# Attention lead-in by chunks with the keys split first, and two-chosen experts chunk by chunk, in an eight-stage layer stack

### What is the reference?

```python
def _L0_attn_a_ref(x, Wk, Wq, Wv, Wu, bu):
    keys = x @ jnp.triu(Wk).T
    queries = x @ jnp.tril(Wq).T
    values = x @ Wv.T
    ...                                  # 16 heads of 8
    dot = jnp.einsum('bqhs,bkhs->bhqk', queries, keys) * scale
    att = jax.nn.softmax(dot, axis=-1)
    out = jnp.einsum('bhqk,bkhs->bqhs', att, values).reshape(b, t, e)
    return out @ Wu.T + bu

def _L0_ffn_ref(x, w12, w3, gate_w):
    scores = jnp.einsum('btd,ed->bte', x, gate_w)
    topk_scores, topk_idx = jax.lax.top_k(scores, 2)
    topk_probs = jax.nn.softmax(topk_scores, axis=-1)
    total_probs = jnp.sum(jax.nn.one_hot(topk_idx, E) * topk_probs[..., None], axis=-2)
    h12 = jnp.einsum('btd,ehd->bteh', x, w12)
    hidden = jax.nn.silu(h12[..., :H]) * h12[..., H:]
    expert_out = jnp.einsum('bteh,edh->bted', hidden, w3)
    return jnp.sum(total_probs[..., None] * expert_out, axis=-2)

x = x + _L0_attn_a_ref(_layernorm(x), ...)
x = x + _L0_ffn_ref(_layernorm(x), ...)      # experts_top2 "e1"
x = x + _L0_attn_b_ref(_layernorm(x), ...)   # selective scan
x = x + _L0_ffn_ref(_layernorm(x), ...)      # experts_top2 "e2"
...                                          # four more stages, unchanged
```

### What does the change do?

x comes in four transfers of a chunk each and the first block no longer waits for them. The attention's norm works by chunk, with its root as a power on GpSimd; the keys of a chunk are projected before its queries and stay in PSUM for the split; the casts of the second parts move from VectorE to ScalarE. Of the queries chunk 0 is split with the keys, chunks 1 to 3 later, partly on GpSimd. Head 0's stacks are filled straight from the parts in SBUF, without DRAM. The values are projected between the first pass-1 units, the bias is added to x later, 12 matmuls on zeros are run ahead of the first transposes, and only five weights are issued at the start, the others after head 0's maxima are stored. A top-2 stage norms, transposes, scores and chooses chunk by chunk: those of chunk c+1 run between experts 3 and 7 of chunk c. It has no hardware loop, takes its root from GpSimd, and gets the two probabilities from a Tanh in place of an Exp. The point at which semaphores are cleared moves from ahead of stages 3 and 6 to ahead of stages 2 and 5 (counted from 0). Lines that are only taken away stand in the kernel above and are mostly left out here, as are new semaphores.

```diff
--- before.py
+++ after.py
+        bank, cols = self.core.ps[:, self.banks[c % len(self.banks)], :], slice(c * CH, (c + 1) * CH)
+        if self.high is not None:
+            nc.scalar.copy(self.high[:, cols], bank)
         nc.scalar.copy(self.outT[:, cols], bank).then_inc(self.T_ready, 1)
...
@@ -323,7 +324,9 @@
         xn, xnT = core.xn, core.xnT
-        ln = LayerNorm(core, ctx, "ln_a", core.x, xn, xnT)
+        ln = ChunkNorm(core, ctx, "ln_a", core.x, xn, xnT, (4, 5))
+        idle = sb("idle", [P, CH], BF16)
+        K_BANK, Q_BANK, V_BANK = (0, 1, 2, 3), (6, 4, 5, 6), (4, 5, 6, 4)
...
@@ -385,18 +402,37 @@
+        FIRST = 16 * sum(KTIMES)
+        EARLY = ("Wk0", "Wq0", "Wv0", "bu", "Wu0")
 
         @block.sync
         def _(sp):
-            core.load_weights(sp)
+            core.load_weights(sp, EARLY)
+
+            def place_q(p, group, cols):
+                for row in (p * HD, (3 + p) * HD, 5 * HD)[:NPART - p]:
+                    sp.dma_start(qst[0][row:row + HD, cols], parts[0:HD, 0, p, cols]).then_inc(q_low[group], 16)
+
+            for p, (k_part, q_part) in enumerate(((k_first, q_first), (k_second, q_second), (k_third, q0_third))):
+                sp.wait_ge(q_part, 1)
+                place_q(p, 0, slice(0, CH))
+                sp.wait_ge(k_part, NC_)
+                for i in range(KTIMES[p]):
+                    row = (sum(KTIMES[:p]) + i) * HD
+                    sp.dma_start(kst[0][row:row + HD, :], parts[0:HD, 1, p, :]).then_inc(k_low, 16)
+            for group, first, end in ((1, 1, 2), (2, 2, NC_)):
+                for p, (q_part, count) in enumerate(((q_first, end), (q_second, end), (q_third, end - 1))):
+                    sp.wait_ge(q_part, count)
+                    place_q(p, group, slice(first * CH, end * CH))
             for which, dram in enumerate((qd, kd)):
                 for p in range(NPART):
-                    if p == 0:
-                        sp.wait_ge(first_parts, NC_ * (which + 1))
-                    else:
-                        sp.wait_ge(split_done, 3 * NC_ * which + (p + 1) * NC_)
                     sp.dma_start(dram[:, p].rearrange("h s t -> h s t"),
                                  parts[:, which, p, :]).then_inc(parts_stored, 16)
+            sp.wait_ge(k_low, FIRST)
+            for landed in q_low:
+                sp.wait_ge(landed, FIRST)
+            for stacks in (qst, kst):
+                sp.dma_start(stacks[0][HALF:HALF + KROWS, :], stacks[0][0:KROWS, :]).then_inc(first_high, 16)
             sp.wait_ge(parts_stored, 16 * 2 * NPART)
             sp.wait_ge(ones_set, NBUF + 2)
 
@@ -429,9 +465,12 @@
                                  o_sb[32 * c:32 * c + VROWS, :]).then_inc(o_stored, 16)
 
             for head in range(NBUF):
-                load_stack(head, head)
+                if head:
+                    load_stack(head, head)
                 sp.dma_start(kst[head][HALF + KROWS:ROWS, :], ones[:]).then_inc(ones_placed, 16)
-            for head in range(NBUF - 1):
+            store_max(0, 0)
+            core.load_weights(sp, [name for name in w if name not in EARLY])
+            for head in range(1, NBUF - 1):
                 store_max(head, head)
             store_o(0)
             with sp.Fori(1, LOOPED) as j:
...
@@ -464,20 +503,28 @@
-            core.loaded(pool, "Wq0", "Wk0")
-            for name, sign in (("Wq0", 1), ("Wk0", -1)):
+            ln.set_power(pool)
+            ln.root(pool, 0)
+            for name, sign in (("Wk0", -1), ("Wq0", 1)):
+                core.loaded(pool, name)
                 nc.gpsimd.affine_select(out=w[name][:], in_=w[name][:], pattern=[[sign, P]], channel_multiplier=-sign,
                                         base=0, compare_op=ALU.is_ge, fill=0.0).then_inc(masked, 1)
+            for c in range(1, NC_):
+                ln.root(pool, c)
             nc.gpsimd.memset(ones[:], 1.0).then_inc(ones_set, 1)
             nc.gpsimd.memset(by_one[:], 1.0).then_inc(ones_set, 1)
             for par in range(NBUF):
                 nc.gpsimd.memset(v_head[par][:], 1.0).then_inc(ones_set, 1)
-
-            core.loaded(pool, "bu")
-            pool.wait_ge(ln.normed, NT)
-            for t in range(NT):
-                nc.gpsimd.tensor_tensor(core.x[:, t, :], core.x[:, t, :], w["bu"][:], ALU.add).then_inc(bias_added, 1)
-            pool.wait_ge(proj_used, 2 * NC_ + NC_)
+            for c in range(1, NC_):
+                cols = slice(c * CH, (c + 1) * CH)
+                pool.wait_ge(q_first, c + 1)
+                nc.gpsimd.tensor_tensor(whole[0][:, cols], whole[0][:, cols], parts[:, 0, 0, cols],
+                                        ALU.subtract).then_inc(q_rest, 1)
+                pool.wait_ge(q_second, c + 1)
+                nc.gpsimd.tensor_tensor(parts[:, 0, 2, cols], whole[0][:, cols], parts[:, 0, 1, cols],
+                                        ALU.subtract).then_inc(q_third, 1)
+
+            pool.wait_ge(v_copied, NC_)
...
                 nc.gpsimd.memset(a[:], 1.0).then_inc(cleared, 1)
+            core.loaded(pool, "bu")
+            pool.wait_ge(ln.normed, NT)
+            for t in range(NT):
+                nc.gpsimd.tensor_tensor(core.x[:, t, :], core.x[:, t, :], w["bu"][:], ALU.add).then_inc(bias_added, 1)
 
...
@@ -520,29 +571,44 @@
+            def find_k(c):
+                pe.wait_ge(ln.T_ready, c + 1)
+                nc.tensor.matmul(core.ps[:, K_BANK[c], :], w["Wk0"][:], xnT[:, c * CH:(c + 1) * CH],
+                                 start=True, stop=True).then_inc(k_found, 1)
+
+            def find_q(c):
+                nc.tensor.matmul(core.ps[:, Q_BANK[c], :], w["Wq0"][:], xnT[:, c * CH:(c + 1) * CH],
+                                 start=True, stop=True).then_inc(q_found, 1)
+
+            def find_v(g):
+                if g < NC_ - 1:
+                    pe.wait_ge(q_whole, g + 1)
+                else:
+                    pe.wait_ge(v_copied, 1)
+                for k in range(TPC):
+                    last = nc.tensor.matmul(core.ps[:, V_BANK[g], k * P:(k + 1) * P], tile_of(xnT, g * TPC + k),
+                                            w["Wv0"][:], start=True, stop=True)
+                last.then_inc(v_found, 1)
+
+            pe.wait_ge(idle_set, 1)
+            for _ in range(12):
+                nc.tensor.matmul(core.ps[:, 3, :], idle[:, 0:P], idle[:], start=True, stop=True)
+            pe.wait_ge(core.ident_in, 16)
+            ln.turn(pe, 0)
+            ln.turn(pe, 1)
             pe.wait_ge(masked, 2)
-            n = 0
-            for name in ("Wq0", "Wk0"):
-                for c in range(NC_):
-                    if name == "Wq0":
-                        pe.wait_ge(ln.T_ready, c + 1)
-                    if n >= 4:
-                        pe.wait_ge(proj_used, n - 3)
-                    nc.tensor.matmul(core.ps[:, 4 + n % 4, :], w[name][:], xnT[:, c * CH:(c + 1) * CH],
-                                     start=True, stop=True).then_inc(proj, 1)
-                    n += 1
-
+            find_k(0)
+            find_q(0)
+            for c in range(1, NC_):
+                if c + 1 < NC_:
+                    pe.wait_ge(ln.T_ready, c)
+                    ln.turn(pe, c + 1)
+                find_k(c)
+            find_q(1)
+            find_q(2)
+            pe.wait_ge(q_rest, 1)
+            find_q(3)
...
@@ -553,7 +619,14 @@
-                        pe.wait_ge(stacked[buf], j * STACK + STACK)
+                        if buf:
+                            pe.wait_ge(stacked[buf], j * STACK + STACK)
+                        elif first_body:
+                            pe.wait_ge(k_low, FIRST)
+                        else:
+                            pe.wait_ge(stacked[buf], j * STACK)
+                    if first_body and buf == 0 and u in (0, TPC, 2 * TPC) and b == 0 and r == 0:
+                        pe.wait_ge(q_low[u // TPC], FIRST)
+                        if first_body and m == 0:
+                            pe.wait_ge(first_high, 32)
                     pe.wait_ge(ones_placed, 16 * NBUF)
+                    pe.wait_ge(v_copied, NC_)
                 slot(0, gs, True, gs >= LAG_S, gs >= LAG_V)
+                if gs in range(2, 2 + NC_):
+                    find_v(gs - 2)
...
@@ -613,18 +691,55 @@
+            def first_k(c):
+                cols = slice(c * CH, (c + 1) * CH)
+                act.wait_ge(k_found, c + 1)
+                nc.scalar.copy(parts[:, 1, 0, cols], core.ps[:, K_BANK[c], :]).then_inc(k_first, 1)
+
+            def second_k(c):
+                cols = slice(c * CH, (c + 1) * CH)
+                act.wait_ge(k_rest, c + 1)
+                nc.scalar.copy(parts[:, 1, 1, cols], whole[1][:, cols]).then_inc(k_second, 1)
+
+            def first_q(c):
+                cols = slice(c * CH, (c + 1) * CH)
+                act.wait_ge(q_found, c + 1)
+                if c:
+                    nc.scalar.mul(whole[0][:, cols], core.ps[:, Q_BANK[c], :], SCALE).then_inc(q_whole, 1)
```

(287 more changed lines are left out.)

162 lines of the change are left out of this document (55 added, 107 removed).

### What did one profiled run look like?

How to read it: one execution, slowest core, us unless ns; L and a number is a source line. 1 busy time by engine, 2 the same in 40 slices (tenths; PEclk the granted TensorE clock), 3 DMA queues, 4 the chain that set the end, 5 groups by cost and what they waited for, 6 DMA issues and landing times. The chain is left out here.

```text
span 1859.7 us, 27986 instructions
## 1 busy us (share of the span) xinstructions
PE 1504.6 (81%) x8404; PEld 776.2 (42%) x8404; DVE 1450.8 (78%) x2457; ACT 898.7 (48%) x1698; POOL 356.7 (19%) x390
## 2 busy tenths in 40 slices
PE   3699998998989998599956566665999769886698
PEld 2011221221212211388842122222888558666586
DVE  5799998998989993565577999998655558579674
ACT  3068887887778888332227333333322332230221
POOL 4000000000000000000013666662000114323143
PEclk9589999999999999799979899988999879989699
DMA  7100010000000001000001222220000012200123
GB/s 262 48 2 22 24 36 25 22 22 22 22 23 22 28 17 47 7 1 1 0 0 26 68 63 62 73 62 12 1 1 0 1 47 71 68 1 1 46 68 94
DMA packets 39528, 65.92 MB, mean 35 GB/s; under 512 B 11471, under 2 KB 16287, under 8 KB 38680
## 3 DMA queue, kind: packets, MB, share of 16 engines
q1 hardware_dynamic: 39400, 64.29, 11.3%
HBM read 57.28 MB, written 6.88 MB: 35 GB/s over the span
## 5 line engine op out<-in xcount | busy, mean ns | idle before, releaser
L688 DVE TENSOR_REDUCE row_max<-ps 128x1 f32<-128x1024 f32 x512 | 602.0, 1220 | 59.9 <-PE ps L560 52.2
L636 ACT ACTIVATE probs<-ps 128x512 f32<-128x512 f32 x1024 | 529.6, 604 | 113.1 <-PE ps L573 112.8
L560 PE MATMUL ps<-k_stack,q_stack 48*128 48x512 bf16 x1024 | 326.6, 406 | 59.9 <-DMA k_stack<-k_parts_dram 21.4
L573 PE MATMUL ps<-q_stack,k_stack 51*128 51x512 bf16 x1024 | 341.4, 390 | 13.0 <-ACT probs L636 11.0
L590 PE MATMUL ps<-probs,v_head 128*16 128x512 f32 x2048 | 276.0, 606 | 0.5 <-issue 0.3
L560 PEld LDWEIGHTS ps<-k_stack,q_stack 48*128 48x128 bf16 x1024 | 72.6, 95 | 408.8 <-DVE row_max L688 358.1
L1137 PE MATMUL ps<-s_hc,ident 128*128 128x512 f32 x256 | 142.9, 645 | 98.9 <-DVE s_hc L1337 98.9
L1073 POOL TENSOR_TENSOR s_dbx<-s_dx_c,s_b_rows 128x512 f32<-128x512 f32 x128 | 163.7, 1302 | 96.8 <-DVE s_h L1328 59.1
L845 ACT ACTIVATE e_gate<-ps 128x512 f32<-128x512 f32 x128 | 76.1, 598 | 201.4 <-PE ps L220 196.2
L1328 DVE TENSOR_TENSOR_SCAN s_h<-ps,s_state,s_dbx 128x512 f32<-128x512 f32 x128 | 156.8, 1266 | 0.9 <-DVE x_res L1305 0.9
L874 DVE TENSOR_TENSOR e_hidden<-e_gate,ps 128x512 f32<-128x512 f32 x128 | 87.6, 687 | 60.1 <-ACT e_gate L845 51.5
(11 more groups left out here) (344 smaller groups left out, 1989.0 us busy)
## 6 DMA issues: line engine op xcount, KB each, us to landing
s_b_rows<-s_b_dram SPq DMA_DIRECT2D x64, 256.0 KB, 3.1
m_spread<-m_probs_dram SPq DMA_DIRECT2D x128, 128.0 KB, 3.0
q_stack<-q_parts_dram SPq DMA_DIRECT2D x32, 96.0 KB
k_stack<-k_parts_dram SPq DMA_DIRECT2D x32, 96.0 KB
w_w<-w_dram SPq DMA_DIRECT2D x1, 2048.0 KB, 8.5
q_stack<-q_parts_dram SPq DMA_DIRECT2D x32, 64.0 KB
k_stack<-k_parts_dram SPq DMA_DIRECT2D x32, 64.0 KB
o_dram<-o_sb SPq DMA_DIRECT2D x64, 32.0 KB
```

The costliest lines, as they stand in the source:

```text
L560: last = nc.tensor.matmul(core.ps[:, 2 * b + r, :], qst[buf][0:KROWS, u * P:(u + 1) * P], kst[buf][0:KROWS, key:key + CH], start=True, sto ...
L573: nc.tensor.matmul(core.ps[:, S_BANK + n % S_RING, :], kst[buf][HALF:ROWS, kt * P:(kt + 1) * P], qst[buf][HALF:ROWS, c * CH:(c + 1) * CH], ...
L636: nc.scalar.activation(probs[:, us % RING, c * CH:(c + 1) * CH], core.ps[:, S_BANK + n % S_RING, :], ACT.Exp).then_inc(exp_done, 1)
L688: nc.vector.tensor_reduce(mx[:, u, b:b + 1], core.ps[:, 2 * b:2 * b + 2, :], mybir.AxisListType.XY, ALU.max).then_inc(max_done, 1)
```

### How fast was the old version?

| | |
|---|---|
| time, median of 3 runs | 1860.84 us (1859.8 to 1864.69) |
| the profiled execution | 1861.46 us, span 1859.7 us |
| busy share of the span | TensorE 81%, VectorE 78%, ScalarE 48%, GpSimd 19% |
| TensorE's granted clock, mean over the span | 0.914 of full |
| VectorE starts on x, first attention score, first row maximum | 9.08, 55.87, 56.91 us |
| VectorE before the first maximum | statistics 3.3 and 1.3 us, norm 4.3 us, splits 5.9, 3.4 and 5.0 us for keys and queries together |
| top-2 stage e1, start to last add | 777.47 to 945.91 us |
| top-2 stage e2, first up projection to last add | 1297.75 to 1455.82 us |
| table loads of ScalarE on the lines of Tanh (L1676), Silu (L1684) and the warm Silu (L1692) of the top-4 stage | 0, 0 and 2 |

### Did it help?

Run time went down by 2.2%.

The changed kernel took 1820.08 us (median of 4 runs, 1816.58 to 1822.05) against 1861.84 us of the kernel before in the same comparison: a ratio of 0.9775, 95% interval 0.9756 to 0.9794. The profiled execution took 1821.37 us, its span is 1819.6 us, 40.1 us shorter than before.

What follows compares the result with a forecast made beforehand. Bounds: the first score's wait for stacked keys and queries, and TensorE in top-2 stages, after 29.2 us before expert 2's up projection. 1860.8 - 24 - 17.5 = 1819 us, range 1807 to 1833.

Steps and rivals of the forecast that it cites:

- the attention's lead-in: Start of attention, up to head 0's row maxima: first score 27 us earlier, values projections give back about 3, net -24 us.
- two top-2 stages: Experts' top-2 stages: one chunk's norm lets projections start sooner; net -8.7 us each, -17.5 us for both.
- The first score's time: First pass-1 score in the attention: claimed to start near 28.5 us, 27 us earlier.
- VectorE's last split: Before the first score: VectorE's norms, splits and small operations, with stalls, claimed to end near 24.5 us.
- 3 us of transfer: Between last split and first score: last key part goes straight into the stack, about 3 us more.
- 3 us of stalls: VectorE's work on norms and splits before the first score: some 3 us of stalls assumed.
- The values projection: Moved in between head 0's row maxima: claimed to give back about 3 us.
- The up projection of expert 2: In each top-2 stage: claimed to start near 795 us, 12 us earlier, without waiting for three chunks' norms and selection.
- The transposes and scores of the other three chunks: In each top-2 stage: they enter TensorE's stream and cost +3.3 us.
- The counter-case: Unrolled experts and small VectorE operations stall TensorE 0.7 us per expert, 45 us over 64: about 1864 us; slower 0.03.
- No table load: In the top-2 stages: the chunk's norm needs no table load, since Tanh and Silu already share one.

Runs made afterwards that it cites:

- e1: Not a run: the top-2 stage ahead of the scan; in the changed kernel 160.2 us from stage start to last add, 168.4 before.
- e2: Not a run: the top-2 stage after the scan; in the changed kernel 160.95 us from stage start to last add, 167.2 before.

### Why the forecast held, and which of its terms did not

The forecast was 1819 us, from 24 us for the attention's lead-in and 8.7 us for each of two top-2 stages; 1820.08 us was measured. The total was right, and several terms were off by amounts that cancel, which is partly luck. In the traces the lead-in up to the end of head 0's maxima gives 22.2 us for the 24 forecast, the two top-2 stages give 14.5 us for 17.5, and 3.5 us come from stretches for which nothing was forecast.

**The main cause is the earlier start of the attention's row maxima.** The first one moved from 56.91 to 28.52 us, and with the lead-in changed alone the kernel took 1832.02 us instead of 1863.86 (6.6 of these 31.8 us lie behind head 0 and do not come from the earlier start; see below). Three things make these 28.4 us in the trace: VectorE starts on x at 4.87 us instead of 9.08 (4.2 us); from there to the last key split 16.9 us pass instead of 31.7 (14.8 us), as only the keys and a quarter of the queries are split ahead of it and the casts have moved to ScalarE; and from the last split to the first score 5.7 us instead of 15.1 (9.4 us), without the way through DRAM. Two steps were undone one at a time: with the keys taken through DRAM again the first score came at 34.00 us instead of 27.48 and the kernel took 1827.75 us; with the first score held until all query chunks were in the stack it came at 35.09 us and the kernel took 1827.01 us. The earlier arrival of x, the norm by chunk and the casts on ScalarE were read from the trace and not undone singly.

**The first score's time was right by two errors.** Forecast was 28.5 us: VectorE's last split near 24.5 us and 3 us of transfer, with slack; measured were 21.78 us and 5.7 us to a first score at 27.48 us. VectorE was idle for 0.4 us of the 16.9 us up to its last split, where 3 us of stalls were assumed. The step that was missing is the queue of transfers: filling the stack without DRAM takes twelve small transfers, each about 0.65 us to issue, and the last key part waited 3.3 us for its turn behind them. The flight of that last transfer from the start of its issue to the first score is 2.4 us; the Trainium skill, "DMA: Bandwidth & Descriptors", section "Anatomy of one DMA — SWDGE (gpsimd) path", gives a fixed cost of about 2.0 us for a transfer issued from GpSimd; this one of 32 KB was issued from SyncE, and its 2.4 us are near that figure.

**The values projection was priced at half its cost.** Forecast were 3 us of lost VectorE time; it is 6.2 us: four projections of 2.07 us, each leaving VectorE idle for 1.46 to 1.74 us. The forecast did not read TensorE's clock in the stretch into which they were moved. There (28 to 72 us of the changed kernel) the granted clock is 0.50, the lower level of 1.2 GHz, as it is in the kernel before from 56.9 to 95 us, where it could have been read. TensorE is busy for 2.16 of the 2.35 us that VectorE takes for a unit (one tile of queries), and has no room for them. With three of the four moved to the 5.8 us in which TensorE waits for the stacks, head 0's maxima ended 4.9 us earlier and the kernel took 1812.60 us: the loss is real, lasting, and avoidable.

**Something unforeseen returned as much.** Behind head 0 the attention ran 6.3 us faster than before, in a loop whose matmuls are unchanged. At each of three back edges TensorE stops without waiting for anything that the profile shows; these gaps fell from 4.20, 4.01 and 3.75 us to 2.39, 2.94 and 2.71 us, which is 3.9 of the 6.3 us. Of the other 2.4 us, 1.2 lie at the eleven further changes of heads, where VectorE's wait is 0.43 to 0.46 us instead of 0.53 to 0.59; the rest was not taken apart. The kernel before with six unused matmuls ahead of it has gaps of 5.86, 5.90 and 5.87 us and VectorE's waits as they were. So code in front of the loop that computes nothing is enough to move the three gaps by 5.7 us in sum, against the 3.9 us by which they fell here. That the changed lead-in shortened them in this way is plausible but not shown: it has as many matmuls ahead of the first back edge as the padded kernel (1368, against 1356 in the kernel before) and less than half its gap. The Trainium skill, "Runtime: NRT & Kernel Launch", section "Instruction fetch mechanics", says that a taken branch whose target is outside the fetched window must wait for the page to be fetched, and that pages are blocks of 256 instructions. By that rule, the traces agree in kind: a gap without a releaser stands at every back edge, the same three times over within 0.6 us, and its length changes when the code in front is longer. No run here shows the fetch itself. Which position is best was not tried.

**The top-2 stages were sized well at their start and a little too high at their end.** The up projection of expert 2 was forecast 12 us earlier within the stage and comes 12.04 us earlier in e1 (17.12 us after the stage's start, 29.16 before). The transposes and scores of the other three chunks and what waits with them then give back 3.8 us, forecast 3.3. Net 8.2 us in e1, as forecast (8.7), but 6.3 us in e2. There expert 2 starts only 10.1 us earlier: the old stage had been faster in e2 (27.99 us to that point), and in the new one TensorE ran its first projections at the lower clock for 6 us there, against 3.6 us in e1. With the new stage alone the kernel took 1848.74 us instead of 1863.86.

**The counter-case did not occur.** It was that the unrolled experts with small VectorE operations between them would make TensorE wait in every expert, for about 1864 us in all. TensorE is busy for 36.00 of 36 us in the middle of e1, while VectorE is busy for 24.45 us of the same window (21.24 of 38 before). No table load came with it either, as forecast: the whole new stage has one, of 1.28 us at its start, where the old one had four.

**What stays open.** The four stages behind e2, whose code is unchanged, take 3.6 us more than before. In all five traces of kernels with the new attention they take 407.3 to 407.6 us, in the kernel before 403.9, with the new experts alone 405.2 and with nothing but the six unused matmuls 405.7. So the loss goes with the new attention and not with the experts, and part of it comes without any change of the computation. The moved clearing of semaphores is not it: the gap ahead of the first top-4 stage grew by 1.1 us, that ahead of the gated attention fell by 0.8, 0.3 us in sum. What makes the rest was not isolated.

### What carries over to other kernels?

Price work that is slipped between two steps of a busy loop at the granted clock of that stretch, and look first for a wait ahead of the loop that can hold it: here 5.8 us of waiting stood right in front. When a way through DRAM is replaced by many small transfers on one queue, the time to issue them becomes a term of its own. A sum that comes out right does not show that its terms are: compare the traces stretch by stretch, since here +6.2 and -6.3 us stood side by side.

### What did the runs show that was not expected?

TensorE's stop at a hardware loop's back edge ranges from 2.4 to 5.9 us in kernels whose loop has the same matmuls and waits, and is the same within 0.6 us at all three edges of one kernel and in kernels with the same attention code. A difference of some microseconds between two variants of a kernel with loops may come from this alone: adding six unused matmuls, which should take nothing from the path, raised the time from head 0's to head 15's last maximum from 615.1 us to 619.9 in the one run made of it.
